# Value matmuls in pairs and all row maxima in every other step of a fused attention and expert tower

### What is the reference?

```python
h = table[:, 192:256][ids]                      # 8 x 2048 tokens, 64 wide, float32
q, k, v = projections(layernorm(h))             # rotary part of 16 columns
wei = softmax(where(tril, q @ k.T / 8, -inf))   # each batch 2048 x 2048, causal
h = h + wei @ v
f = relu(layernorm(h) @ Wi.T + bi)              # 128 wide
for l in range(2):                              # one shared and one routed expert, route per 64 tokens
    f = relu(f @ Ws[l].T + bs[l] + f @ Wr[l, e].T + br[l, e] + f)
out = h + f @ Wo.T + bo
```

### What does the change do?

Value matmuls now stand only in odd steps, where two chunks are multiplied one after the other: those of three and of two steps ago. All 40 pieces of a batch stand in odd steps, four in each, three of them at point 0 and one at point 1. The transposition of the maxima of the last block moves from point 1 of step 9 to point 0 of step 10, and before the first batch two pieces fewer are done.

```diff
-MT_AT = (12.5, 16, NS + 2, NS + 9.5)
+MT_AT = (12.5, 16, NS + 2, NS + 10)
...
-MAX_AT = {11: 3, 12: 1,
-          13: 2, 14: 3, 15: 3,
-          16: 2, 17: 3, 18: 2, 19: 3, NS: 1, NS + 1: 1,
-          NS + 2: 2, NS + 3: 1, NS + 4: 2, NS + 5: 2, NS + 6: 2, NS + 7: 3, NS + 8: 3, NS + 9: 1}
+MAX_AT = {s: 4 for s in range(11, NS + 10, 2)}
...
-MAX_FIRST = {12: 2, 13: 2, 15: 4, 16: 4, 17: 3, 18: 3, 19: 4}
+MAX_FIRST = {12: 2, 13: 2, 15: 4, 16: 4, 17: 3, 18: 3, 19: 2}
...
+        def early(todo):
+
+            return 3 if len(todo) == 4 else (len(todo) + 1) // 2
...
# TensorE's step (VectorE's step takes the same new half)
-                half = (len(todo) + 1) // 2
+                half = early(todo)
                 for point in range(2):
-                    if point == 1:
-                        lb, lpar, ls = lagging(b, par, s, LAG)
-                        if exists(lb):
-                            values(lb, lpar, ls)
+                    if point == 1 and s % 2 == 1:
+                        for lag in (LAG + 1, LAG):
+                            lb, lpar, ls = lagging(b, par, s, lag)
+                            if exists(lb):
+                                values(lb, lpar, ls)
```

### What did one profiled run look like?

The page is one execution under the profiler, slowest core; times in us unless marked ns, Lnnn a source line. Parts: engine busy times, 40 slices in busy tenths (PEclk is TensorE's granted clock), DMA queues, the critical chain, the costliest instruction groups (busy, mean ns, idle before and its releaser), DMA issues.

```text
span 681.4 us, 9210 instructions
## 1 busy us (share of the span) xinstructions
PE 596.9 (88%) x2926; PEld 379.1 (56%) x2926; DVE 339.6 (50%) x740; ACT 337.1 (49%) x544; POOL 337.7 (50%) x440
## 2 busy tenths in 40 slices
PE   0125699989999999999999999999999999999937
PEld 0114354546566656665666566655766666655526
DVE  2125566666345744566356635574457534661140
ACT  5012243435665556545664565455654565446525
POOL 5657464367824685267535872578434430231120
PEclk9999599999999999999999999999999999999979
DMA  7476114412442045213541235205520352101021
GB/s 83 17 181 150 42 13 99 113 27 41 105 132 65 9 118 146 62 16 71 157 92 20 55 96 148 43 10 134 134 63 2 85 140 70 32 8 46 18 70 31
DMA packets 52673, 50.16 MB, mean 74 GB/s; under 512 B 26066, under 2 KB 37138, under 8 KB 52626
## 3 DMA queue, kind: packets, MB, share of 16 engines
q1 hardware_dynamic: 48530, 45.37, 24.3%
q0 software_dynamic: 4096, 4.20, 7.9%
HBM read 7.47 MB, written 4.19 MB: 17 GB/s over the span
## 4 chain that ended last, share of the span: by engine, by line
PE 78%; issue 7%; POOL 7%; DVE 5%; ACT 1%; POOLq 0%; DVEq 0%; DMA 0%
PE Y L691 19%; PE S L672 10%; PE S L673 9%; PE M L749 8%; PE F L781 7%; POOL G L536 5%; PE S L749 4%; PE T L718 4%; PE F L761 4%; PE F L786 3%; PE T L723 2%; PE F L769 2%; DVE pm L941 1%; PE F L772 1%; PE S L781 1%
## 5 line engine op out<-in xcount | busy, mean ns | idle before, releaser
L576 ACT ACTIVATE prob<-S 128x1024 f32<-128x1024 f32 (+2 forms) x160 | 143.3, 896 | 136.9 <-PE S L673 135.1
L691 PE MATMUL Y<-prob,X 128*64 128x512 f32 (+3 forms) x640 | 158.7, 553 | 0.0
L536 POOL DMA_INDIRECT G<-in_table,rows_all x128 | 126.5, 988 | 29.0 <-issue 23.6
L672 PE MATMUL S<-Q,K 128*128 128x512 f32 (+1 forms) x320 | 128.7, 406 | 6.8 <-DVE pm L941 5.6
L673 PE MATMUL S<-Q,K 128*128 128x512 f32 (+1 forms) x320 | 116.6, 369 | 0.0
L941 DVE TENSOR_REDUCE pm<-M 128x1 f32<-128x512 f32 x93 | 64.2, 690 | 69.8 <-PE M L749 69.2
L473 POOL TENSOR_TENSOR stat<-stat,lnc 128x16 f32<-128x16 f32 (+1 forms) x54 | 55.3, 1025 | 76.3 <-DVE stat L920 27.1
L941 DVE TENSOR_REDUCE pm<-S 128x1 f32<-128x512 f32 x99 | 67.2, 688 | 38.3 <-PE S L749 38.0
L672 PEld LDWEIGHTS S<-Q,K 128*128 128x128 f32 x320 | 61.0, 191 | 28.0 <-issue 10.3
L749 PEld LDWEIGHTS M<-K,Q 128*128 128x128 f32 x148 | 28.1, 190 | 84.5 <-issue 42.2
L749 PE MATMUL M<-K,Q 128*128 128x512 f32 (+2 forms) x148 | 70.7, 477 | 0.8 <-DVE pm L941 0.8
(11 more groups left out here) (137 smaller groups left out, 810.5 us busy)
## 6 DMA issues: line engine op xcount, KB each, us to landing
K<-QKh SPq DMA_DIRECT2D x64, 128.0 KB
Q<-QKh SPq DMA_DIRECT2D x64, 128.0 KB
wexp<-experts SPq DMA_DIRECT2D x60, 129.0 KB, 2.4
K<-QKl SPq DMA_DIRECT2D x32, 128.0 KB
Q<-QKl SPq DMA_DIRECT2D x32, 128.0 KB
H<-G SPq DMA_DIRECT2D x8, 512.0 KB
out<-O SPq DMA_DIRECT2D x32, 128.0 KB, 2.0
G<-in_table,rows_all POOLq DMA_INDIRECT x128, 3.4
```

The source lines that it names most:

```text
L536: nc.gpsimd.indirect_dma_start(out=G[par][:, t, :], out_offset=None, in_=table_rows, in_offset=bass.IndirectOffsetOnAxis(ap=rows_all[:, TI ...
L576: nc.scalar.activation(prob[s % PBUF][:, first:end], S[s % 2][:, first:end], ACT.Exp).then_inc(p_ready, 1)
L672: nc.tensor.matmul(dst, K1[par][:, ks], Q1[par][:, qs], start=True, stop=False)
L691: ins = nc.tensor.matmul(Y[D * half:D * half + D, q0:q0 + w], X[par][:, part[0], :], prob[s % PBUF][:, col:col + w], start=first and not ( ...
```

### What were the times without the change?

| | |
|---|---|
| median of three runs | 684.64 us |
| profiled execution | 683.09 us, span 681.4 us |
| TensorE (PE) busy | 596.9 us, 88% of the span |
| VectorE, ScalarE, GpSimd busy | 339.6, 337.1, 337.7 us |
| chain that ended last | PE 78%, issue 7%, POOL 7%, DVE 5% |
| 245 to 320 us: PE, DVE, ACT busy | 73.89, 41.19, 41.96 of 75 us |
| longest waits of TensorE | 19.4 and 10.2 us, each once, one for `X` at the start and one for `X2s` at the end |

### What happened to the run time?

Change in run time: +7.4%.

The changed kernel takes 734.45 us (median of four runs, 733.37 to 736.29) against 684.05 us beside it on the same chip: ratio 1.0741, 95% interval 1.072 to 1.0761. It is 50 us slower. The direction of the forecast held and the size did not: 12 us were forecast, and the range ended at 711.

The account below looks back on a forecast made before the run. The prediction took TensorE to bound the kernel: 684.6 us, less 15 for fewer switches between kinds of matmul, plus 28 for lost cover, gave about 697 us. It predicted 696 us, range 679 to 711.

Parts of the forecast that it names:

- TensorE bounds the kernel: In the steady stretches TensorE is busy some 73.9 of 75 us, so its order of work and resulting waits set the price.
- Fewer changes between kinds of matmul give back 15 us: Value matmuls in pairs save 0.3 to 0.45 us per pair of steps, over about 44 pairs: some -15 us.
- The feed-forward stages lose their cover: Even steps 10 to 18, seven batches: TensorE idles for bank F without values between; 35 times about 0.8 us net, +28 us.
- the two uses of `T` in one point: Step 10 additionally has two uses of bank T in one point; no separate size given.
- The moved maxima cost what they cost before: The maxima moved to odd steps add no time to the kernel.
- The way to the other side: Second value groups stream without fill, ScalarE hides most waits: -32 us against some +15, about 668 us; faster had chance 0.24.

### Why was the prediction right in direction and wrong in size?

The prediction was 696 us with a range of 679 to 711; the kernel took 734.45 us, 50.4 us more than before. The main cause of the miss is the moved maxima, which the forecast counted at nothing: moved by themselves they made the kernel 57.5 us slower, and on top of the pairing they still cost 22.4 us (50.4 less 28.0), mainly because TensorE waits for VectorE's reductions. The pairing by itself cost 28.0 us where the forecast had 13.

Three places were undone. The largest is lost cover: the value matmuls had stood between two feed-forward stages that share the bank `F`, and putting them back there from step 12 on made an otherwise equal kernel 18.4 us faster (716.62 to 698.27 us). The second is a rule of the first batch by which each maximum waits for the reduction of the one before: relaxing it took off 13.8 us. The third, VectorE's sums ahead of its reductions, gave 3.3 us. The rest, 14.9 us, lies in the other steps around the moved maxima, less what the pairing gains.

That the direction came out right is in part luck. The forecast added up what the pairing costs and gains, +13 us; with the maxima moved, as in the change, the pairing takes 7 us off (57.5 to 50.4 over the kernel before), so there the loss comes from the term that was counted at nothing.

**TensorE bounds the kernel, so the change is priced by its order of work and by what that makes it wait for: right.** It was busy 73.68 of 75 us between 470 and 545 us before and 66.44 after, with the granted clock at 1.00 in both, so in the steady batches the clock explains nothing. Its waits for banks and reductions are what grew. In that stretch VectorE was busy for 35.75 of 75 us and ScalarE for 39.99: neither was short of time, only late at the moment that counted. The row of before, then that of after:

```profile
470.00:545.00 75.00, 73.68 (x375) 47.55 (x374) 41.60 (x88) 41.86 (x70) 33.45 (x45) 1.00 0.31 79
470.00:545.00 75.00, 66.44 (x347) 45.84 (x346) 35.75 (x81) 39.99 (x65) 39.83 (x52) 1.00 0.33 77
```

**Fewer changes between kinds of matmul give back 15 us: right in kind, and near in size with some luck.** With the pairing alone TensorE was busy 17.3 us less (596.9 to 579.6); with the maxima moved as well, the pairing cut 21.2 us (606.9 to 585.7). Over all 80 pairs of steps that is 0.22 and 0.27 us each, where 0.3 to 0.45 us had been counted for 44 of them. A row of TensorE's timeline after the change shows one pair:

```profile
420.78 1.94 PE L692 MATMUL Y<-prob,X 128*64 128x512 f32 x8
422.64 0.50 PE L750 MATMUL M<-K,Q 128*128 128x512 f32 x1
```

Two groups take 1.86 us from start to start where one took 1.01. The Trainium skill, "TensorEngine Tiling (Array Packing)", section Key Properties, says that changing the tiling mode drains the engine. The value matmuls are of form `128*64` and stand between others of form `128*128`; the second group's 0.85 us instead of 1.01 agrees with it, though no run here separates that drain from a change of data type.

**The feed-forward stages lose their cover, 0.8 us net in each of five even steps and seven batches, +28 us: right in kind, too large, and wrong at step 10.** The measured loss is 2.6 us per batch, 0.65 us for each of the four pairs of steps from 12 on, 18 us in all. Steps 10 and 11 hardly lose by the pairing: with the maxima moved they took 10.87 us with single values and 9.99 with pairs, and with the maxima as before 8.63 and 8.87. What the trace shows in step 10 is the transposition of the last maxima, moved into it by the same change: it uses bank `T` directly behind another transposition and waits 1.06 us for ScalarE's copy, seven times. It was not moved back by itself, so its price is not shown; with the pairing alone, where it stays in step 9, the next use of `T` in step 10 waits for the same copy, 4.8 us in all. The prediction named the two uses of `T` in one point, but put no separate price on them.

```profile
423.80 0.38 PE L716 MATMUL T<-ident_keep,X 128*128 128x128 f32 x2
425.24 0.27 PE L727 MATMUL T<-ident_keep,nm 128*4 128x128 f32 x1 [1.06 <-ACT XT L593]
```

**"The moved maxima cost what they cost before": this step failed.** They were counted as TensorE time, which is about 0.23 us each in the traces, and not with the 0.69 us reduction that frees the bank. With the maxima moved alone the kernel took 740.34 us, 57.5 us over the one before: TensorE was busy for 10.0 us more (596.9 to 606.9) and idle for 46 us more, 24 of them in front of maxima in `M`. With the pairing alone 710.82 us, 28.0 over, and there too TensorE waited for reductions, 15.1 us for those in `M` and 8.7 us before scores. Together they cost 50.4 us and not the sum; the traces show that the second value group gives VectorE time before the fourth maximum (waits for `M` fall from 24.8 to 16.5 us). Three costs can be told apart:

- In the first batch each maximum waits for all before it. Four in a step stand 1.58 us apart, and the batch takes 79.0 us instead of 63.3. With the rule of the other batches it takes 68.1, and the kernel is 36.6 instead of 50.4 us over the one before. Part of it is the clock: with those waits TensorE is granted 0.56 between 85 and 90 us and reaches 1.00 at 100, before the change at 85; by busy time and missing clock that is an estimate of some 4 us. This wait was in the code that the change touches and was overlooked.
- In step 3 of every batch VectorE sums for the layer norm for 1.22 us ahead of three reductions, and TensorE waits 1.5 us for the third. The Trainium skill, "PSUM — Partial Sum Buffer", section Engine vs sequencer instructions, calls VectorE's queue strictly first in, first out, and the trace agrees: moving the sums behind the reductions cut the step pair from 7.23 to 5.97 us. The kernel gained just 3.3 us (36.6 to 33.3 over the kernel before), since steps 8 to 11 gave half of it back.
- With no piece in an even step such as step 0, a step there has only its scores and lasts 0.9 us. The first maximum of the odd step borrows the bank whose exponential has then only begun, and waits up to 0.54 us; 6.4 us in all over 18 times. This comes from reading the trace and was not tried by itself.

**The way to the other side, 668 us by pairs that stream without fill and a ScalarE that gets ahead, did not come.** Its first half was true, as two value groups take 1.86 us and not twice 1.01; its second was not: the scores release ScalarE, and of its 156.6 us of idle time before exponentials 155.1 ended with them.

What stays open: with the three repairs together (the first batch waits like the others, the sums stand behind the reductions, the values stand in every step from 12 on) 14.9 us remain over the kernel before (698.27 against 683.36). By the step lengths 4 us lie in the first batch and about 2 us in every later one, in steps 0 to 3 and 10-11 less the gain of steps 4 to 7. The place of the moved transposition and the empty even steps may account for it, but neither was undone alone.

### What carries over to other kernels?

Work of the bottleneck engine that stands between the filling and the reuse of a single bank is cover: before moving it, add up what the other engines do there in their own order, from the moment that releases them, and expect the gap to stay. Moving work costs the engine that consumes it as well: count the reduction, and what stands ahead of it in that engine's queue, and not the 0.23 us matmul alone. And look through every wait that the moved work goes by, also those of a first or last round, since a rule that was cheap at one to three pieces a step cost 14 us at four.

### What did the runs show that I had not expected?

- A 1.0 us value group cost 0.15 us where it covered a wait (1.61 against 1.46 us between two groups of feed-forward matmuls in bank `F`), so a matmul's price depends on what is waiting behind it.
- The two parts of the change cover each other's costs: pairing the values alone cost 28.0 us and moving the maxima alone 57.5, both together 50.4.
- Waits in the first batch held the clock down: 0.50 to 0.88 between 80 and 100 us, where the kernel before had 0.71 and then 1.00.
- A wait can be moved out of sight: putting VectorE's sums behind the reductions took 1.26 us per batch off steps 2-3 and left the batch only 0.6 us shorter.
